# A second norm applied by one engine, and another order at the convolution's ends and the last layer's first and last tiles

### What does this kernel compute?

```python
x = layernorm(x + selective_ssm(x))
x = layernorm(x + mixture_of_experts(x))     # second norm
x = layernorm(x + fft_conv(x, k))            # a causal convolution along the sequence, one filter per 4 channels
# last layer, q() rounds blocks of 16 to FP4 and scales them back
xq = q(x)
h = silu(xq @ q(w_gate).T) * (xq @ q(w_up).T)
x = layernorm(x + q(h) @ q(w_down).T)
```

### Which lines change?

ACT writes all four tiles of a group in the second norm. In the convolution's first batch `direct` is cut in two halves that stand before and after the first carry; in the last batch its first half stands before the last carry. DVE adds the last batch's sum to tiles 0 to 3 first, takes the statistics of tiles 0 and 1, then adds the rest; the statistics of tiles 2 and 3 stand between the roundings of the first tiles. For the last tile DVE does the two rounding steps that POOL did, and the add and statistics of tile 29 come behind them. Some semaphores are merged: the loads of `Wout` and `b_out` count into `cols_in`, the clearing of `gwT` into `w96_clear`.

```diff
@@ POOL, last layer
-                round_h(i, k)
+                if ahead > 0:
+                    round_h(i, k)
-            for i in range(4):
+            for i in range(2):
                 root3(i, i % 2)
             for i in range(3):
                 round_x(i, i % 2)
+                if i < 2:
+                    root3(i + 2, i % 2)
@@ ACT
-            act.wait_ge(s("cols_in"), 16 * 4 * B)
+            act.wait_ge(s("cols_in"), 16 * 6 * B)
-                ln_apply(g, "ln2_root", "x2_ready", range(4 * g, 4 * g + 3))
+                ln_apply(g, "ln2_root", "x2_ready", range(4 * g, 4 * g + 4))
@@ PE, convolution
-            def direct(n):
+            def direct(n, a):
                 if n:
-                    pe.wait_ge(s("conv_read"), 4 * n)
-                for q in range(QUAD):
+                    pe.wait_ge(s("conv_read"), 4 * (n - 1) + 2 * a + 2)
+                for q in range(a * (QUAD // 2), (a + 1) * (QUAD // 2)):
...
             enter(0)
             for b in range(BATCHES):
+                if b == 0:
+                    direct(0, 0)
                 carry(b, 0)
-                if b:
+                if b == 0:
+                    direct(0, 1)
+                else:
                     leave(b - 1)
                 carry(b, 1)
                 if b + 1 < BATCHES:
                     enter(b + 1)
+                else:
+                    direct(b, 0)
                 carry(b, 2)
-                direct(b)
+                if 0 < b < BATCHES - 1:
+                    direct(b, 0)
+                if b > 0:
+                    direct(b, 1)
             leave(BATCHES - 1)
@@ PE, last layer
             def hq_cols(i, k):
-                pe.wait_ge(s("hq_ready"), i + 1)
+                if isinstance(i, int) and i == NT - 1:
+                    pe.wait_ge(s("hq_last"), 1)
+                else:
+                    pe.wait_ge(s("hq_ready"), i + 1)
@@ DVE
-            def ln2_apply(g):
...
-                if g:
-                    ln2_apply(g - 1)
-            ln2_apply(NT // 4 - 1)
+            def add_conv(n, lo, hi):
+                for a in range(2):
+                    for par in range(2):
+                        own = xs[:, n, par, a][:, lo:hi]
+                        V.tensor_tensor(own, own, psum[2 + par][:, a, :].rearrange("p (i q c) -> p i q c", i=NT, c=CH)[:, lo:hi], ALU.add
+                                        ).then_inc(s("conv_read"), 1)
             for n in range(BATCHES):
                 dve.wait_ge(s("conv_done"), n + 1)
+                add_conv(n, 0, NT if n < BATCHES - 1 else FIRST)
...
-            for i in range(4):
+            for i in range(2):
                 variance(in_var(i, i % 2))
+            add_conv(BATCHES - 1, FIRST, NT)
             for i in range(3):
                 n, x = 0, x_blocks(i, i % 2)
                 for j in range(7):
                     n = blocks_step(j, n, *x)
+                if i < 2:
+                    variance(in_var(i + 2, i % 2))
...
             for i in range(NT - 4, NT):
-                tile(i, i % 2, ahead=NT - 1 - i)
-            for i in range(NT - 2, NT):
+                tile(i, i % 2, ahead=NT - 1 - i, last=i == NT - 1)
+            k = (NT - 1) % 2
+            dve.wait_ge(s("hq_summed"), NT)
+            n = step(V.tensor_tensor(hq_w[k], hq_w[k], hq_m[k], ALU.subtract))
+            after(n)
+            blocks = lambda v: v.rearrange("p (b f) -> p b f", f=FB)
+            V.tensor_tensor(blocks(hq[k]), blocks(hq_w[k]), hq_scale[k].unsqueeze(2).broadcast_to([P, FI // FB, FB]), ALU.mult
+                            ).then_inc(s("hq_last"), 1)
+            for i in range(NT - 3, NT):
                 add_down(i, i % 2)
                 variance(out_var(i, i % 2))
```

More of the change, by code:

```diff
@@ L54 @@
 FLAST = FI - (FT - 1) * P
+FIRST = 4
 RINT = 1.5 * 2.0 ** 23
@@ L295, in _ @@
                              ).then_inc(s("cols_in"), 16)
-                sp.dma_start(woB[own, D * b:D * (b + 1)], Wout).then_inc(s("wo_in"), 16)
+                sp.dma_start(woB[own, D * b:D * (b + 1)], Wout).then_inc(s("cols_in"), 16)
                 sp.dma_start(woB[32 * b + NS:32 * b + NS + 1, D * b:D * (b + 1)],
-                             b_out.rearrange("(a n) -> a n", a=1)).then_inc(s("wo_in"), 16)
+                             b_out.rearrange("(a n) -> a n", a=1)).then_inc(s("cols_in"), 16)
             sp.dma_start(vw[NK:P, 0, 1:], kb).then_inc(s("late_in"), 16)
@@ L436, in _ @@
                                     pattern=[[-1, P]], channel_multiplier=1).then_inc(s("ident_ready"), 1)
-            nc.gpsimd.memset(gwT, 0.0).then_inc(s("gwT_clear"), 1)
+            nc.gpsimd.memset(gwT, 0.0).then_inc(s("w96_clear"), 1)
             nc.gpsimd.memset(w96, 0.0).then_inc(s("w96_clear"), 1)
@@ L857, in gate_turned @@
             def gate_turned():
-                pe.wait_ge(s("w96_clear"), 2)
+                pe.wait_ge(s("w96_clear"), 3)
                 pe.wait_ge(s("ksum_ready"), 1)
@@ L878, in parts_turned @@
                 pe.wait_ge(s("late_in"), 16 * 5)
-                pe.wait_ge(s("wo_in"), 16 * 2 * B)
+                pe.wait_ge(s("cols_in"), 16 * 6 * B)
                 nc.tensor.transpose(bank(0)[:, 0:E * HT], b1r[0:E * HT, :], ident[0:E * HT, 0:E * HT])
@@ L1115, in _ @@
             pe.wait_ge(s("x2_ready"), NT // 4)
-            pe.wait_ge(s("x2_ready_too"), NT // 4)
             enter(0)
             for b in range(BATCHES):
+                if b == 0:
+                    direct(0, 0)
                 carry(b, 0)
-                if b:
+                if b == 0:
+                    direct(0, 1)
+                else:
                     leave(b - 1)
@@ L1227, in _ @@
             link(V.tensor_copy(vw[0:NK, 0, 1:], kac[0:NK, 0, :]))
-            dve.wait_ge(s("gwT_clear"), 1)
+            dve.wait_ge(s("w96_clear"), 3)
             dve.wait_ge(s("gwT_done"), 1)
             V.tensor_copy(gwT[:, :, 0:E], bank(6)[:, 0:KT * E].rearrange("p (k n) -> p k n", k=KT)).then_inc(s("gwT_ready"), 1)
-            dve.wait_ge(s("w96_clear"), 2)
+            dve.wait_ge(s("w96_clear"), 3)
             dve.wait_ge(s("win_in"), 16 * KT)
@@ L1257, in _ @@
             dve.wait_ge(s("pool_consts"), 6)
-            dve.wait_ge(s("cols_in"), 16 * 4 * B)
+            dve.wait_ge(s("cols_in"), 16 * 6 * B)
             link(V.tensor_reduce(at_bias, ident[:, :].rearrange("p (b n) -> p n b", n=2 * NS)[:, NS, :], AX_X, ALU.add))
@@ L1585, in out_var, with tile @@
                 return i, st4, mv4, ve4, k, "ln4_var"
-            def tile(i, k, ahead=4, behind=True):
+            def tile(i, k, ahead=4, behind=True, last=False):
                 h_product(i, k)
@@ L1602, in tile @@
                         nv = variance_step(j + 1, nv, *v)
-                    if behind and j == 2:
+                    if behind and not last and j == 2:
                         add_down(i - 2, k)
-                    if behind and j == 3:
+                    if behind and not last and j == 3:
                         v = out_var(i - 2, k)
-                    if behind and 3 <= j < 6:
+                    if behind and not last and 3 <= j < 6:
                         nv = variance_step(j - 3, nv, *v)
@@ L1620, in _ @@
                     n = blocks_step(j, n, *x)
+                if i < 2:
+                    variance(in_var(i + 2, i % 2))
+            dve.wait_ge(s("conv_read"), 4 * (BATCHES + 1))
             for i in range(4):
```

### What did one profiled run look like?

The page is one execution under the profiler, slowest core; times in us unless marked ns, Lnnn a source line. Parts: engine busy times, 40 slices in busy tenths (PEclk is TensorE's granted clock), DMA queues, the critical chain, the costliest instruction groups (busy, mean ns, idle before and its releaser), DMA issues.

```text
span 1078.0 us, 21285 instructions
## 1 busy us (share of the span) xinstructions
PE 942.1 (87%) x5840; PEld 782.1 (73%) x5841; DVE 629.2 (58%) x1785; ACT 413.1 (38%) x1105; POOL 488.3 (45%) x635
## 2 busy tenths in 40 slices
PE   5854469999979989999999999539589999999995
PEld 3322359999969989999999999439456666676664
DVE  4767834555534554455104545341478899999983
ACT  5546224444424433444444444353123333333331
POOL 1004363434424433444344343230157888888863
PEclk8977589999989999999999999859889999999997
DMA  5039736576679998775877765550000000000000
GB/s 178 1 103 356 208 105 197 181 213 206 191 193 277 266 270 255 239 210 172 247 251 204 226 195 147 134 116 2 2 1 10 15 15 19 15 15 15 15 20 19
DMA packets 126018, 148.33 MB, mean 138 GB/s; under 512 B 52556, under 2 KB 104600, under 8 KB 125336
## 3 DMA queue, kind: packets, MB, share of 16 engines
q1 hardware_dynamic: 111288, 128.67, 37.9%
q0 software_dynamic: 13680, 19.05, 9.2%
q10 hardware_dynamic: 1008, 0.13, 0.1%
HBM read 120.18 MB, written 31.84 MB: 141 GB/s over the span
## 4 chain that ended last, share of the span: by engine, by line
PE 79%; DVE 8%; DMA 4%; ACT 3%; POOL 2%; SPq 2%; issue 2%; ACTq 0%; POOLq 0%; DVEq 0%
PE bank L990 23%; PE bank L1000 21%; PE bank L1149 14%; PE bank L1175 8%; PE bank L1161 2%; DVE stats L1302 2%; DMA W<-in_L_ffn_w 2%; PE bank L1089 2%; PE bank L905 2%; PE bank L1100 1%; PE bank L1020 1%; PE bank L969 1%; SPq L377 1%; ACT R L640 1%; PE bank L1079 1%
## 5 line engine op out<-in xcount | busy, mean ns | idle before, releaser
L990 PEld LDWEIGHTS bank<-X,W 128*128 128x128 f32 x2272 | 268.8, 194 | 14.2 <-issue 10.7
L990 PE MATMUL bank<-X,W 128*128 128x128 f32 x2272 | 269.4, 278 | 9.9 <-DMA W<-in_L_ffn_w 9.9
L1000 PE MATMUL bank<-W,X 128*128 x1136 | 257.0, 379 | 0.7 <-DVE X L1430 0.7
L499 POOL DMA_INDIRECT x_rows<-X,scatter_ids x71 | 114.9, 1619 | 263.4 <-ACT X L731 113.2
L1000 PEld LDWEIGHTS bank<-W,X 128*128 128x128 f32 x1136 | 210.3, 190 | 26.8 <-issue 1.1
L718 ACT ACTIVATE X<-bank,b1T 128x128 f32<-128x128 f32 x568 | 162.0, 368 | 109.5 <-PE bank L990 109.5
L1430 DVE TENSOR_TENSOR X<-bank,X 128x256 f32<-128x256 f32 x71 | 30.2, 425 | 272.7 <-PE bank L1000 272.7
L1149 PE MATMUL bank<-W 128*128 128x352 f32 x512 | 160.9, 468 | 0.9 <-ACT W L779 0.9
L1419 DVE SCALAR_TENSOR_TENSOR W<-kac,W 128x64 f32<-128x64 f32 x511 | 145.8, 285 | 16.5
L1149 PEld LDWEIGHTS bank<-W 128*128 128x128 f32 x512 | 96.7, 194 | 50.9 <-issue 3.3
L731 ACT ACTIVATE X<-X 128x256 f32<-128x256 f32 x71 | 36.1, 509 | 204.6 <-DVE X L1430 204.6
(11 more groups left out here) (227 smaller groups left out, 1101.3 us busy)
## 6 DMA issues: line engine op xcount, KB each, us to landing
W<-in_L_ffn_w SPq DMA_DIRECT2D x79, 1024.0 KB, 12.0
x_rows<-X SPq DMA_DIRECT2D x16, 512.0 KB, 8.4
X<-in_L_attn_x SPq DMA_DIRECT2D x8, 512.0 KB, 8.5
t_rows<-k_rows SPq DMA_DIRECT2D x4, 1024.0 KB, 9.1
R<-t_rows SPq DMA_DIRECT2D x4, 1024.0 KB, 8.4
X<-x_rows SPq DMA_DIRECT2D x8, 512.0 KB, 7.5
out<-X SPq DMA_DIRECT2D x32, 128.0 KB, 1.7
v_rows<-W SPq DMA_DIRECT2D x3, 1024.0 KB, 12.0
```

The source lines that it names most:

```text
L499: pool.indirect_dma_start(out=x2_rows, in_=y_out[k], in_offset=None, compute_op=ALU.add, out_offset=bass.IndirectOffsetOnAxis(ap=scatter_i ...
L990: last = nc.tensor.matmul(bank(2 + 2 * k + hb)[:, P * q:P * q + P], w1_cur[k][:, kt, (4 * hb + q) * P:(4 * hb + q + 1) * P], xgT[k][:, kt, ...
L1000: last = nc.tensor.matmul(bank(6)[:, 0:D], hT[k][:, q, :], W2[:, bass.ds(e * (HT * D) + q * D, D)], start=(q == 0), stop=(q == HT - 1))
```

### How fast was the old version?

| | us |
|---|---|
| median of 3 runs (lowest, highest) | 1076.02 (1074.42, 1078.46) |
| profiled execution: its time, its span | 1079.73, 1078.0 |
| PE, DVE, POOL, ACT busy in the span | 942.1, 629.2, 488.3, 413.1 |

### What did the forecast say?

The matrix engine was taken to bound the kernel's middle, with the change acting at three seams where it waits or is refilled. Terms: -1.0 + 0.9 - 0.9 - 2.3 - 0.1 = -3.4 us, giving 1072.6 us, range 1068.8 to 1076.

### Faster or slower?

Faster: a run takes 0.54% less time than it did.

The changed kernel took 1072.2 us (median of 20 runs, 1066.68 to 1077.7), the kernel before 1077.9 us in the same runs (median of 20, 1073.55 to 1085.31). The ratio is 0.9946 with a 95% interval of 0.9925 to 0.9967, which is 5.8 us less, between 3.6 and 8.1. The profiled execution after took 1077.7 us with a span of 1076.0, so it lies at the slow end of its 20 runs; the two spans alone would show 2 us.

A forecast was written before the change was run, and what follows sets the result against it.

The forecast's parts named there:

- The second norm: Second norm: without its own row DVE needs about 1.95 us per group instead of 2.25, gaining about 1.0 us.
- The first batch: Convolution's first batch: filled waits gain about 1.0 us, a new wait for two copies costs about 1.9; net loss 0.9.
- The last batch: Convolution's last batch: the wait before its third carry is filled, gaining 0.9 us.
- The add and the first tiles: Into the last layer: add before first statistics shrinks from 2.48 to 0.6 us; 2.3 gained, through to first gate product.
- The last tile: Last tile: transposes come about 1.9 us earlier, but ACT applies tile 29 before evacuating tile 31; gain about 0.1 us.
- The way to a slower kernel that the forecast named: Second batch: the new 1.9 us wait drops the clock for the whole batch, some 5 us back, 1078 us; slower 0.06.

### Why was the prediction right in its direction and in four of its five parts?

The forecast was 3.4 us less, by five terms; the measured gain is 5.8 us with an interval of 3.6 to 8.1. The direction was right and the size too small. That the forecast time (1072.6 us) came within 0.4 us of the measured one (1072.2) is in part luck: it was counted from a median of 1076.02 us of three runs, while 20 runs of the kernel before gave 1077.9. The odds were 0.69 on a time within 0.5% and 0.25 on a faster one; the ratio of 0.9946 lies just beyond that border, and its interval on both sides of it.

The main cause of the gain is the seam from the convolution into the last layer: with the last batch's order, the split add and the first tiles' order alone, the kernel took 1075.98 against 1080.94 us, ratio 0.9963 (0.9938 to 0.9988). In its trace the way from the second batch's second carry to the last `leave` is 0.68 us shorter (29.58 to 28.90) and the way from there to the last layer's first transposes 2.5 us (13.39 to 10.89). Eight traces were taken: of the kernels before and after, and of six kernels that each hold a part of the change. Together the two ways took 42.6 to 43.0 us in the three of them with the old order and 39.8 in all five with the new one.

Term by term:

- *The second norm, forecast -1.0.* From its first statistics to the convolution's first `enter`, all eight traces put it at 21.24 us with DVE's share and at 19.95 or 19.96 without: -1.28. The mechanism was the one named. ACT, which had paused for POOL between groups of three rows, runs 32 rows in 15.82 us, 0.49 each, without a break.
- *The first batch, forecast a loss of 0.9; this term was mis-sized.* It counted the two filled waits of 1.00 us at half their worth, since the direct product would run there partly at the low clock, against a new wait of 1.9 us. The new wait is there in every trace of the new order, 1.81 us, released by ACT's copy of the state. But no net loss shows. The stretch from the first `enter` to the second batch's second carry took 18.00 and 18.01 us in the old order and 18.10 in the new one where the clock rose early, and 20.80 and 21.46 against 20.82 and 20.66 where it rose late. In the first case the two waits that are gone, 2.0 us, are worth what the new one costs. In the late case (the kernels before and after) half of the direct product did run slow, 3.33 us against 2.05, but the first two carries behind it then ran at the full clock, 1.54 and 1.32 us instead of 2.82 and 2.40, which the forecast put at nothing. With the first batch's new order alone the kernel's ratio was 0.9999 (0.9972 to 1.0027), too wide by itself to tell 0 from 0.9 us.
- *The last batch, forecast -0.9.* It came to -0.67. The wait of 1.00 us is filled as forecast, but the half of the direct product that fills it waits 0.29 us for DVE's add of the batch before.
- *The add and the first tiles, forecast -2.3.* From the last `leave` to the last layer's first transposes it took 13.39, 13.03 and 13.39 us in the three traces with the old order and 10.88 or 10.89 in the five with the new one, so 2.1 to 2.5 us less, 2.4 in the mean. The step named was the right one: 4.66 us from the start of the add to the first block maximum, where it was 7.12. It passes through to the first gate product as forecast, which starts 12.01 us behind the last `leave` instead of 14.51.
- *The last tile, forecast -0.1.* From the last tile's product of silu and up to the last apply, the mean of the four traces with the old order is 18.94 us ((19.23 + 18.72 + 18.83 + 18.97) / 4), that of the three with the new one 18.53: -0.4. The reason given for the small gain was shown: with tile 29's add put back ahead of the rounding, and nothing else, the stretch took 15.18 us, of which 1.72 us come from the earlier last down product and 1.64 from its clock (3.05 us instead of 4.69). In the changed kernel ACT has to apply tile 29 (1062.53) before it evacuates the last transposes (1063.04), which had been started at 1060.01. The Trainium skill says in "PSUM — Partial Sum Buffer", section "Engine vs sequencer instructions", that ScalarE, VectorE and GpSimd work through strict first-in-first-out queues; these three starts agree with it.

With the measured sizes the sum is -1.3 + 0 - 0.7 - 2.4 - 0.4 = -4.8 us, inside the interval. The two profiles beside each other gave only -3.75 for these stretches, because the last layer, from its first transposes to the last tile's product, took 1.38 us more in the one of after. That is not the change: all of it lies ahead of the fourth tile's transposes, where the clock was low for part of the time, and the kernel with only the first batch's new order, whose last layer is the old one, took 274.78 us there against 274.76.

The way to a slower kernel that the forecast named, the clock falling in the new wait, occurred in two of the three traces that have this wait: the carry and the `leave` behind it took 2.53 and 2.65 us, or 2.70 and 2.48, instead of 1.54 and 2.04, which is 1.6 us, not 5. The whole second batch never ran low.

Open: the remaining 1 us of the measured gain, which lies within the interval. The merged semaphores of the first stages were not tried by themselves; the second norm began at 694.96 to 697.62 us in the four kernels that have them and at 693.83 to 696.46 in the four that don't. These overlap, and the first four are later in the mean (696.5 against 695.3 us), so no gain from the merging shows.

### What carries over to other kernels?

Moving work into a wait also takes it from where it stood: ask what it hid there before counting the gain. Where one engine's list is reordered, follow every wait through the lists that were not, since an engine that works in order can hold an urgent copy behind a small job that the new order made late. And a gain of a few microseconds is found by cutting the traces of several kernels at the same instructions: here two stretches agreed to a hundredth wherever the code was the same and moved with it, while two others swung by 2.2 to 3.5 us between identical codes, and of those a single pair of traces says nothing.

### What did the runs show of the hardware?

TensorE's clock rose at quite different times behind the same beginning. After some 24 to 26 us without a product, the convolution's first `enter` took 3.25 or 3.26 us in all eight traces, at the low of the two levels (1.2 and 2.4 GHz); at the full one an `enter` takes 1.75. Behind it, with the same instructions and the same waits of 1.0 us, the first carry began at once at the full level in two traces of the old order (1.54 us, 4.2 us after the first product), while in two others it took 2.82 us, the second carry 2.40 us, and the clock rose during the next `enter`, more than 10 us after the first product. That alone moved the stretch from the first `enter` to the second batch's second carry between 18.00 and 21.46 us, more than any part of the change. The Trainium skill says in "TensorE: Matmul & The Clock Gate", section "Part 1: The HAM clock gate (the "warmup" mystery)", that the number of slow products at a start differs from run to run of the same kernel; these traces agree, and show its price. A wait of 1.81 us behind products at the full level was followed by the low level in two traces and not in a third. What decides it can't be told from these runs.
